# Expert blocks whose down-projection catches up with the up-projection midway, with the next layer norm moved among them and the position bias built after the routing

### What does this kernel compute?

```python
def _layernorm(x, axis=-1, eps=1e-05):
    m = jnp.mean(x, axis=axis, keepdims=True)
    v = jnp.var(x, axis=axis, keepdims=True)
    return (x - m) / jnp.sqrt(v + eps)

# attention: T = 1024, C = 256, H = 16 heads of D = 128
q = rmsnorm((x @ Wq).reshape(B, T, H, D), q_rms_w)
k = rmsnorm((x @ Wk).reshape(B, T, H, D), k_rms_w)
v = (x @ Wv).reshape(B, T, H, D)
dist = jnp.maximum(idx[:, None] - idx[None, :], 0)
scores = jnp.einsum('bthd,bshd->bhts', q, k) * scale - dist * ALIBI_SLOPES[:, None, None]   # causal
y = rmsnorm(jnp.einsum('bhts,bshd->bhtd', softmax(scores), v), subln_w)
return y.transpose(0, 2, 1, 3).reshape(B, T, H * D) @ Wproj

# feed-forward: E = 8 experts of INTER = 176, top K = 2, and one shared expert
scores = jnp.sqrt(jax.nn.softplus(xt @ gate_w.T))
_, idx = jax.lax.top_k(scores + gate_b, K)
cw = jnp.einsum('tk,tke->te', jnp.take_along_axis(scores, idx, axis=1), one_hot(idx, E))
def _expert(xt, w1, w2, w3, cw=None):
    h = silu(xt @ w1.T) * (xt @ w3.T)
    if cw is not None:
        h = cw[:, None] * h
    return h @ w2.T
return sum(_expert(xt, w1[e], w2[e], w3[e], cw[:, e]) for e in range(E)) + _expert(xt, sw1, sw2, sw3)

x = x + 0.5 * ffn(layernorm(x))
x = x + attention(layernorm(x))
x = x + 0.5 * ffn(layernorm(x))
```

### What was edited?

The distance between a unit's split (`hi`, `lo`) and its up-projection, and between the down-projection and the up-projection, becomes a function of the unit: the first units keep six steps, then two units are split and projected down in some steps until, from unit 10 of the first half on, the down-projection stands two steps behind, and in the second half three. The ring of split results grows from 3 to 4 slots; the pairs of PSUM banks A and B are used three in turn up to unit 14 and two in turn after it, which leaves banks 4 and 5 for the transposes of the next layer norm. In the first block the first half's sum is added at step 15, its layer norm follows from step 16 on amid the remaining units, with a table load for logarithm and exponential and one back to silu, and another table load at step 25. On GpSimd the position bias (`iota`, `affine_select` and two `tensor_scalar`) waits until the last routing operation of VectorE.

```diff
--- before.py
+++ after.py
@@ -129,7 +129,7 @@
         ff_s = flat[:, 0:SRING * BANK].rearrange("p (r t) -> p r t", r=SRING)
         ff_m = srow[:, 0:SRING * BANK].rearrange("p (r t) -> p r t", r=SRING)
         ff_h = sq[:, :, :].rearrange("p b d -> p (b d)").rearrange("p (r t) -> p r t", r=2)
-        HRING = 3
+        HRING = 4
         hT_hi, hT_lo = (t[:, 0:2 * HRING, :].rearrange("p a t -> p (a t)").rearrange("p (r t) -> p r t", t=BANK)
                         for t in (pT_hi, pT_lo))
         lgT = flat[0:2 * E, T:2 * T]
@@ -257,9 +257,32 @@
 
             return WEIGHTED * f + min(max(0, d - SHARED), WEIGHTED)
 
+        THREE = JT + 2
+
         def ab_slot(u):
 
-            return u % 3
+            return u % 3 if u < THREE else u % 2
+
+        def ab_before(u):
+
+            return max((v for v in range(u) if ab_slot(v) == ab_slot(u)), default=-1)
+
+        def split_step(d):
+
+            return LAG + d if d < SHARED else max(d + 1, LAG + 3 + (d - 1) // 2)
+
+        def back_step(d):
+
+            return split_step(d) + (1 if SHARED <= d < JT else 2)
+
+        SPLITS = [[d for d in range(2 * JT) if split_step(d) == step] for step in range(2 * JT + 1)]
+        BACKS = [[d for d in range(2 * JT) if back_step(d) == step] for step in range(2 * JT + 3)]
+        SUM_AT = back_step(JT - 1) + 1
+        LN_AT = SUM_AT + 1
+
+        def stream_bank(m):
+
+            return 4 if m == 2 else 2 * (m % 2)
 
         def spans(jt):
 
@@ -407,6 +430,7 @@
 
             pool.wait_ge(s_cast_b0, 1)
             pool.wait_ge(s_cast_b1, 1)
+            pool.wait_ge(s_rt_dve, RT_DVE)
             dist = alibi[:, 1, :]
             pool.iota(dist, pattern=[[-1, T]], base=T - P, channel_multiplier=1,
                       allow_small_or_imprecise_dtypes=True).then_inc(s_dist, 1)
@@ -515,7 +539,7 @@
             def stream_hi(m):
                 for c in range(CC):
                     act.wait_ge(s_xtr, CC * m + c + 1)
-                    act.activation(xT_hi[:, c, half_columns(m % 2)], ps[:, 2 * (m % 2) + c, :], ACT.Copy)\
+                    act.activation(xT_hi[:, c, half_columns(m % 2)], ps[:, stream_bank(m) + c, :], ACT.Copy)\
                         .then_inc(s_xThi, 1)
 
             def copy_logits(f):
@@ -548,32 +572,32 @@
                     need(act, s_down, g - HRING + 1)
                     act.activation(hT_hi[:, g % HRING, :], h, ACT.Copy).then_inc(s_hhi, 1)
 
-                for step in range(2 * JT + LAG):
+                for step in range(2 * JT + 1):
                     g = 2 * JT * f + step
                     if step < 2 * JT:
                         act.wait_ge(s_a, g + 1)
                         need(act, s_m, g - SRING + 1)
                         act.activation(ff_s[:, g % SRING, :], ps[:, A_BANKS[ab_slot(step)], :], ACT.Silu).then_inc(s_silu, 1)
-                    d = step - LAG
-                    if d >= 1 and weighted(d - 1):
-                        hi(d - 1)
-                    if d >= 0 and d < 2 * JT and not weighted(d):
+                    for d in SPLITS[step]:
                         hi(d)
-                    if d == 0:
+                    if step == LAG:
                         act.wait_ge(s_cwtr, f + 1)
                         act.activation(cw_row[:, :], ps[0:TB * E, G_BANK, 0:P], ACT.Copy).then_inc(s_cwrow, 1)
                     if f == 0 and step == JT:
                         split_w(0, 0, 0)
-                    if f == 0 and step == 2 * JT - 1:
+                    if f == 0 and step == LN_AT + 1:
 
                         act.preload_act_table_set("natural_log_exp_and_others")
                         norm_factors(2)
                         row_shifts(2)
-                    if f == 0 and step in (2 * JT, 2 * JT + 1):
-                        k = 2 * (step - 2 * JT)
+                        act.preload_act_table_set("silu_and_others")
+                    if f == 0 and step in (LN_AT + 2, LN_AT + 3):
+                        k = 2 * (step - LN_AT - 2)
                         normalise(2, (k, k + 1))
-                    if f == 0 and step == 2 * JT + 3:
+                    if f == 0 and step == LN_AT + 5:
                         stream_hi(2)
+                    if f == 0 and step == 2 * JT - 1:
+                        act.preload_act_table_set("natural_log_exp_and_others")
 
             def split_w(n, slot, use):
                 act.wait_ge(s_w[slot], 16 * (use + 1))
@@ -743,7 +767,7 @@
                 for c in range(CC):
                     dve.wait_ge(s_xThi, CC * m + c + 1)
                     dst = (slice(None), c, half_columns(m % 2))
-                    dve.tensor_tensor(xT_lo[dst], ps[:, 2 * (m % 2) + c, :], xT_hi[dst].bitcast(F32), ALU.subtract)\
+                    dve.tensor_tensor(xT_lo[dst], ps[:, stream_bank(m) + c, :], xT_hi[dst].bitcast(F32), ALU.subtract)\
                         .then_inc(s_xTlo, 1)
 
             def ffn(f):
@@ -838,20 +862,17 @@
                         dve.scalar_tensor_tensor(rows, ps[:, ACC_BANK + k, :], 0.5, rows, ALU.mult, ALU.add)\
                             .then_inc(s_acc, 1)
 
-                for step_ in range(LAG, 2 * JT + LAG):
-                    d = step_ - LAG
-                    if step_ < 2 * JT:
-                        gate(step_)
-                    if d and weighted(d - 1):
-                        lo(d - 1)
-                    if not weighted(d):
+                for step in range(LAG, 2 * JT + 1):
+                    if step == SUM_AT:
+                        add_half(0)
+                    if step < 2 * JT:
+                        gate(step)
+                    for d in SPLITS[step]:
                         lo(d)
-                    if d == JT + 1:
-                        add_half(0)
-                    if f == 0 and d == JT + 3:
+                    if f == 0 and step == LN_AT:
                         dve.wait_ge(s_acc, 2)
                         norm_stats(2)
-                    if f == 0 and step_ == 2 * JT + 3:
+                    if f == 0 and step == LN_AT + 6:
                         stream_lo(2)
                 add_half(1)
 
@@ -1025,7 +1046,7 @@
                 pe.wait_ge((s_xn0, s_xn)[m % 2], m // 2 + 1)
                 for c in range(CC):
                     for b in range(HB):
-                        last = pe.transpose(ps[:, 2 * (m % 2) + c, b * P:(b + 1) * P],
+                        last = pe.transpose(ps[:, stream_bank(m) + c, b * P:(b + 1) * P],
                                             xn[m % 2][:, b, c * P:(c + 1) * P], ident[:, :])
                     last.then_inc(s_xtr, 1)
 
@@ -1059,14 +1080,14 @@
                     if g == 0:
                         pe.wait_ge(s_cast_a, CC)
                     u = g - 2 * JT * f
-                    if u >= 3:
-                        pe.wait_ge(s_silu, 2 * JT * f + u - 2)
+                    if ab_before(u) >= 0:
+                        pe.wait_ge(s_silu, 2 * JT * f + ab_before(u) + 1)
                     product(A_BANKS[ab_slot(u)], up_a, jt, half).then_inc(s_a, 1)
                     if g == 0:
                         pe.wait_ge(s_cast_b0, 1)
                         pe.wait_ge(s_cast_b1, 1)
-                    if u >= 3:
-                        pe.wait_ge(s_m, 2 * JT * f + u - 2)
+                    if ab_before(u) >= 0:
+                        pe.wait_ge(s_m, 2 * JT * f + ab_before(u) + 1)
                     product(B_BANKS[ab_slot(u)], up_b, jt, half).then_inc(s_b, 1)
 
                 def back(g, half, jt):
@@ -1086,18 +1107,16 @@
                     last.then_inc(s_down, 1)
 
                 units = [(2 * JT * f + JT * half + n, half, jt) for half in range(2) for n, jt in enumerate(TILES[half])]
-                for step in range(2 * JT + LAG):
-                    d = step - LAG
+                for step in range(2 * JT + 3):
                     if step < 2 * JT:
                         up(*units[step])
-                    if d == 0:
+                    if step == LAG:
                         combine_rows()
-                    if d >= 2:
-                        back(*units[d - 2])
-                    if f == 0 and step == 2 * JT + 2:
+                    for d in BACKS[step]:
+                        back(*units[d])
+                    if f == 0 and step == LN_AT + 4:
+                        pe.wait_ge(s_m, THREE)
                         transpose_stream(2)
-                back(*units[-2])
-                back(*units[-1])
 
             transpose_stream(0)
             transpose_stream(1)
```

### What did one profiled run look like?

One profiled execution on the slowest core, in us unless ns is written; L12 is line 12 of the kernel. 1 busy time (PEld: TensorE's weight loads), 2 busy tenths in 40 slices (PEclk: granted clock), 3 DMA queues, 4 the chain that ended last, 5 costly groups with the idle time before them and its releaser, 6 DMA issues.

```text
span 713.1 us, 13639 instructions
## 1 busy us (share of the span) xinstructions
PE 669.5 (94%) x4468; PEld 623.4 (87%) x4468; DVE 514.9 (72%) x1218; ACT 456.3 (64%) x1022; POOL 300.4 (42%) x192
## 2 busy tenths in 40 slices
PE   4999967999999999999999999999999999589996
PEld 3788866889999999999999999999999997568885
DVE  6745563567787967878697787868778797875454
ACT  5434454677786777877677786867778675444332
POOL 3455425345353543545344444534535330204442
PEclk9999997999999999999999999999999999899999
DMA  6283000000010000000000000000000000108400
GB/s 198 69 242 98 1 1 22 2 23 8 23 31 9 23 7 22 10 27 22 7 22 7 22 29 7 22 7 22 7 0 7 8 1 1 48 0 207 120 29 30
DMA packets 18319, 25.78 MB, mean 36 GB/s; under 512 B 2704, under 2 KB 10096, under 8 KB 18288
## 3 DMA queue, kind: packets, MB, share of 16 engines
q1 hardware_dynamic: 18288, 25.38, 12.3%
HBM read 24.26 MB, written 1.11 MB: 36 GB/s over the span
## 4 chain that ended last, share of the span: by engine, by line
PE 81%; DVE 8%; ACT 5%; issue 3%; DMA 1%; POOL 1%; DVEq 0%; SPq 0%; ACTq 0%; POOLq 0%
PE ps L1135 19%; PE ps L1167 14%; PE ps L1116 13%; PE ps L1049 11%; PE ps L1145 8%; PE ps L1082 6%; PE ps L1205 5%; PE ps L1186 4%; DVE pT_lo L900 1%; DVE srow L738 1%; DVE x L956 1%; DVE bn L722 1%; PE ps L1037 1%; ACT srow L600 1%; DMA qT_hi<-cw_dram 1%
## 5 line engine op out<-in xcount | busy, mean ns | idle before, releaser
L900 DVE TENSOR_TENSOR pT_lo<-ps,pT_hi 128x512 fp32r<-128x512 f32 (+1 forms) x192 | 101.7, 551 | 68.1 <-ACT pT_hi L613 68.1
L429 POOL TENSOR_TENSOR sq<-qkv 128x1024 f32<-128x1024 f32 x32 | 60.7, 1897 | 153.4 <-ACT qkv L607 153.4
L607 ACT ACTIVATE qkv<-ps 128x384 f32<-128x384 f32 x128 | 62.5, 489 | 91.2 <-PE ps L1135 89.4
L1116 PE MATMUL ps<-kT,qT_hi 128*128 128x512 f32 (+3 forms) x384 | 109.9, 367 | 5.1 <-DVE qT_lo L905 3.2
L600 ACT ACTIVATE srow<-srow,neg_max 128x128 f32<-128x128 f32 (+7 forms) x128 | 99.0, 774 | 17.8 <-DVE neg_max L889 17.0
L889 DVE CUSTOM_DVE_ANT_0 srow<-ps,alibi 128x128 f32<-128x128 f32 (+7 forms) x128 | 96.3, 752 | 5.2 <-issue 5.1
L435 POOL TENSOR_TENSOR qkv<-qkv,qk_r 128x1024 f32<-128x1024 f32 x32 | 60.7, 1898 | 77.8 <-ACT qk_r L627 77.8
L613 ACT ACTIVATE pT_hi<-ps 128x512 fp32r<-128x512 f32 (+1 forms) x192 | 86.3, 484 | 10.1 <-PE ps L1145 9.2
L1135 PE MATMUL ps<-w_hi,xT_hi 128*128 128x384 f32 x256 | 90.4, 353 | 1.4 <-DVE xT_lo L746 1.4
L1167 PE MATMUL ps<-pT_hi,v_hi 128*128 128x256 f32 x320 | 90.0, 281 | 1.5 <-DVE pT_lo L900 1.5
L1167 PE MATMUL ps<-pT_lo,v_hi 128*128 128x256 f32 x320 | 90.0, 281 | 0.0
(11 more groups left out here) (147 smaller groups left out, 1725.9 us busy)
## 6 DMA issues: line engine op xcount, KB each, us to landing
raw<-w_qkv SPq DMA_DIRECT2D x16, 384.0 KB, 3.0
raw<-w_proj SPq DMA_DIRECT2D x16, 128.0 KB, 2.0
qT_hi<-cw_dram SPq DMA_DIRECT2D x8, 256.0 KB, 5.7
qT_lo<-cw_dram SPq DMA_DIRECT2D x8, 224.0 KB, 4.3
raw<-w_down SPq DMA_DIRECT2D x2, 768.0 KB, 6.4
x<-x_in SPq DMA_DIRECT2D x2, 512.0 KB, 4.0
qT_lo<-cw_dram SPq DMA_DIRECT2D x8, 128.0 KB, 4.3
qT_lo<-cw_dram SPq DMA_DIRECT2D x4, 256.0 KB, 4.1
```

What stands on the lines that cost most here:

```text
L429: pool.tensor_tensor(sq[:, :, :], qk, qk, ALU.mult).then_inc(s_sq, 1)
L607: act.activation(qkv[:, tb, :], ps[:, M_BANK + tb % 2, 0:3 * D], ACT.Copy).then_inc(s_row, 1)
L900: dve.tensor_tensor(pair_part(pT_lo, t, b0, nb), chunk_bank(t, c, nb), pair_part(pT_hi, t, b0, nb).bitcast(F32), ALU.subtract).then_inc(s_ ...
L1116: last = pe.matmul(scores[:, k], a[:, par, q], b[:, par, k], start=n == 0, stop=n == 2)
```

### How fast was the old version?

| | |
|---|---|
| time, median of three | 718.68 us |
| the profiled execution: time, span | 715.06 us, 713.1 us |
| TensorE busy | 669.5 us (94%) |
| VectorE, ScalarE, GpSimd busy | 514.9 us, 456.3 us, 300.4 us |
| share of the chain that ended last: TensorE | 81% |
| TensorE busy, 80 to 90, 90 to 100, 100 to 110 us | 9.66, 7.44, 5.55 us |
| TensorE busy, 695 to 700, 700 to 705, 705 to 713 us | 4.96, 3.20, 3.08 us |
| granted TensorE clock, 30 to 100, 110 to 120, 705 to 713 us | 1.00, 0.77, 0.93 |

### What happened to the run time?

New time over old: 0.990, so faster.

The changed kernel took 711.57 us (median of four runs, 710.36 to 713.37), the kernel before 718.78 (718.11 to 719.16): 7.2 us less, ratio 0.990 [0.988, 0.992]. The forecast was 4.8 us less, and 711.57 lies just under its range. The two profiled executions are nearer to each other than the medians: 715.06 us before and 710.76 after, spans 713.1 and 709.0, so 4.1 us apart, at the same mean clock of 0.987 (the granted TensorE clock as a share of full speed, averaged over the span).

The account below looks back on a forecast made before the run. TensorE was taken as the bound in both expert blocks' steady part, with only idle times at their ends to win. 2.9 + 2.4 - 0.5 = 4.8 us off gave 713.9 us, range 711.9 to 716.6.

Parts of the forecast that it names:

- the sum 2.9 + 2.4 - 0.5 = 4.8 us: Both expert blocks: waits removed at the first and second block's ends, less 0.5 us lost, giving 713.9 us.
- End of the second block, forecast 2.4 us off: After the last up-projection, seven down-projections without waits would end at 705.7 instead of 708.09 us.
- End of the first block, forecast 2.9 us off: After the last up-projection, TensorE's three waits for VectorE's low part, 2.9 us, all go.
- Cost of the catch-up and the moved layer norm, forecast 0.5 us: First block: 0.5 us lost where the layer norm's transposes and table loads now stand between the units.
- Early in the block, counted as nothing: First block: faster routing could return an up-projection's 1.1 us wait, but bias ends about 38 us; nothing counted.
- The way to end slower, six stalled steps of 0.7 us in both blocks: Doubled steps' two weighings and two-slot split ring stall TensorE, 8.4 us in all: 722.3 us; slower given 0.05.

Follow-up runs that it names:

- first block alone: Everything of the change in the first block, second block keeping its six steps, against the kernel before: median 715.68 us against 719.05, ratio 0.9955 [0.9934, 0.9976].

### Why was the prediction too small?

The main cause of the gain, about 4.1 of 7.2 us, is in the main what was forecast: TensorE waits less. At the ends of the two expert blocks 3.4 and 2.4 us of waits for the split are gone and the routing's earlier end gave 1.6 us, while two new waits in the middle of the first block took back 3.3. The two profiled executions, both at a mean granted clock of 0.987, have spans of 713.1 and 709.0 us; the end of the first block came 1.44 us earlier, the stretch from there to the end of the second 2.67 us shorter. With the second block alone changed, the median fell by 2.0 us, ratio 0.9969 [0.9951, 0.9986]. The rest, about 2.5 to 3 us, goes mostly with the time that TensorE spends at half clock, and the forecast had no term for it. Over 59 executions of the kernel before, the lost clock ((1 - mean granted clock) x span) is 15.6 us, over 10 of the changed kernel 12.4, so 3.2 us less, while the mean times are 718.78 and 712.22, 6.6 us apart. Among executions of the kernel before, a microsecond of lost clock goes with 0.57 us of time, so an estimate of its share is 1.8 us; 0.7 of the 6.6 stay open.

- **The step that failed: the sum 2.9 + 2.4 - 0.5 = 4.8 us is made of waits alone, read from one profiled execution, and subtracted from the median of others.** It puts the clock at nothing. The profiled execution of the kernel before took 715.06 us, the median of the timed ones 718.68, and the table of the profile shows both numbers. Those 3.6 us were there to be explained before anything was subtracted. In that execution TensorE ran at full clock through 92 to 100 us, the end of the first block; in another profiled execution of the same program (715.96 us) the clock over that stretch was 0.79 and the block ended 1.46 us later.
- **End of the second block, forecast 2.4 us off: right.** After the change TensorE goes from the last up-projection (up to 700.14 us) to its last down-projection (703.98) without a wait, where 2.4 us of waits stood before.
- **End of the first block, forecast 2.9 us off: undersized.** From the last up-projection's end to 99.97 us, 11.3 us held seven down-projections of 0.95 us and 0.88 us of transposes, so 3.7 us of waits; the change leaves 0.4. The 2.9 were taken from the list of waits, which counts each from the modelled end of a matmul, instead of from the two ends.
- **Cost of the catch-up and the moved layer norm, forecast 0.5 us: it was 2.9 by the list, 3.3 by the matmuls' starts.** The transposes of the layer norm wait 1.1 us for ScalarE's normalising, and the first weighted down-projection waits 1.8 us. The latter comes from the bias: it ended at 38.21 us, and the first weighing could only start then. With the whole change but the bias early, that wait was gone.
- **Early in the block, counted as nothing: TensorE gained 1.6 us.** Without the bias beside it the routing ended 1.57 us earlier, and the up-projection that waits for it started 1.58 us earlier (26.11 instead of 27.69). From that up-projection to the end of the block it took 72.28 us before and 72.42 after. So the waits closed at the end (3.4 us) and the new ones in the middle (3.3 us) nearly cancel there, and the 1.44 us by which the first block ends earlier are the routing's. The late bias is behind both the routing's 1.6 us and the longer new wait: with the bias early that stretch took 71.86 us with 1.7 us of clock lost in it, so by estimate 70.2 without, 2.1 less than before.
- **Luck.** The forecast of 4.8 us lies near the 4.1 of the two traces in part because errors cancel: for the first block it took 2.9 - 0.5 = 2.4 us off, where the terms were 3.4 off, 3.3 on and 1.6 off.
- **The way to end slower, six stalled steps of 0.7 us in both blocks: did not come.** Apart from the one wait of 1.8 us, no step with two down-projections waited for its split in the trace.
- **What the clock adds was tested by filling the waits.** With spare matmuls in TensorE's waits at the ends of both blocks, and nothing else changed, the kernel before went from 719.50 to 718.04 us (ratio 0.9978 [0.9962, 0.9995]) and its lost clock from 15.8 us (17 executions beside it) to 13.0. No wait of the computation was shortened, so the clock is what is left to explain it: about 1.5 us, 0.4 to 2.7 by the interval. The change closes the same waits.
- **What is not settled: where the remaining microsecond or so comes from.** A candidate is the wait for the routing at 27 us. With the whole change but the bias early, that wait was 2.8 us instead of 1.2, the clock over 28 to 34 us was 0.72 instead of 1.00 and over 104 to 134 us 0.72 instead of 0.83, and the kernel took 714.04 us (mean lost clock 15.3 us, as in the kernel before). But the interval of its ratio overlaps that of the changed kernel, and no trace of the kernel before is of an execution near its median.

The Trainium skill, page "TensorE: Matmul & The Clock Gate", section "What's actually happening", says of the slow matmuls at the start of a kernel that their number differs from run to run and that their penalty is under 1% of a typical span. These runs agree that it differs: in one profiled execution of the kernel before the 128x512 matmuls are slow from 15 to 22.2 us, in the other from 20.3 to 23.3 us. Over the whole span the kernel before lost 15.6 us of clock, 2.2%, most of it further in; the part that tells the two kernels apart is about 2.5 us, 0.35% of the time, and yet more than a third of the gain.

### What carries over to other kernels?

Before a sum goes onto a median, compare the profiled execution's own time with that median: where they differ by as much as the sum, the trace does not show the typical execution, and the granted clock of each is the first thing to look at. A wait of TensorE in an otherwise full stretch can cost more than its length, since the clock may fall behind it, so closing it (or moving its work there) can return more than the trace shows. And a forecast of a wait at a stage's end is safer from two ends and the work between them than from the list of waits.

### What did the runs show of the hardware?

- In the first block a dip of the clock to 0.50 (1.2 GHz) took the same each time it came alone: 1.7 us of clock (0.57 over 4 us, 0.79 over 8 us, 0.72 over 6 us). In time it cost about as much where work followed without a wait: from the up-projection at 27 us to the end of the block it took 72.28 us without a dip and 74.00 with the one at 92 to 100 us. Ahead of a wait it cost nothing: with the bias early, the up-projection at 27 us started at 27.43 and 27.69 us in the two traces with slow matmuls at 20 to 23 us, and at 27.36 to 27.86 in the three without.
- It came in some executions and not in others, and more often behind a long wait. After the wait at 27 us the clock over 28 to 34 us was 0.72 in the three traces where that wait was 2.3 to 2.8 us (second block alone, early bias, filled ends), and 1.00 in the four where it was 1.1 to 1.3 us (both of before, both of the changed kernel) and in the one without it (first block alone). After the 1.8 us wait at 41 to 42 us it was 0.72 in two traces and 1.00 in one. The length of a wait alone does not decide it: in one trace of the changed kernel TensorE ran at full speed behind a wait of 2.3 us (until 18.79 us), and in one of the kernel before it fell to half at 20 us behind waits of 1.3 and 1.1 us.
- The recorded clock can be wrong at the start: it says 1.00 over 15 to 22 us in the first trace of the kernel before, where matmuls of 128x512 stand 0.43 us apart, against 0.23 later.
- VectorE and GpSimd slow each other: a 128x64 operation of VectorE took 0.67 us beside the bias and 0.20 without it, another 1.03 and 0.23; the first tensor_scalar of the bias took 2.77 us before and 3.10 us beside VectorE's splits. The Trainium skill, page "SBUF — State Buffer", section "Who interferes with whom", says that the two share a pair of ports, and that where VectorE works in a mode that uses both of its pairs, whoever issues first has the shared one for the whole instruction. The trace agrees that they slow each other, but these two operations did not wait for a whole instruction: the one of 0.67 us ended at 21.44 us, inside the bias's operation of 20.36 to 23.13 us.
